# Routed experts as three single-pass products of split operands, with the tokens stationary

**Trace summary.** One profiled execution on the slowest core, in us unless ns is written; L12 is line 12 of the kernel. 1 busy time (PEld: TensorE's weight loads), 2 busy tenths in 40 slices (PEclk: granted clock), 3 DMA queues, 4 the chain that ended last, 5 costly groups with the idle time before them and its releaser, 6 DMA issues. The chain is left out here.

```text
span 1783.7 us, 26437 instructions
## 1 busy us (share of the span) xinstructions
PE 1621.7 (91%) x8992; PEld 1102.7 (62%) x8992; DVE 901.7 (51%) x2056; ACT 827.9 (46%) x1008; POOL 573.9 (32%) x829
## 2 busy tenths in 40 slices
PE   5979989889998899988974889999999999999986
PEld 4753347633476334763323777878888888888875
DVE  4874339953389533894443665763212212212356
ACT  2557745577455775558751423342222222222353
POOL 0004420144300443005431454556334434444110
PEclk8989999999999999999996999999999999999998
DMA  9110000400003000032005363435688888796695
GB/s 365 60 48 1 0 1 1 85 11 0 2 1 83 13 0 0 1 83 50 13 20 123 119 210 139 172 136 191 164 260 214 202 251 216 203 265 162 179 269 138
DMA packets 89052, 198.57 MB, mean 111 GB/s; under 512 B 13055, under 2 KB 13183, under 8 KB 87024
## 3 DMA queue, kind: packets, MB, share of 16 engines
q1 hardware_dynamic: 61424, 135.52, 22.0%
q0 software_dynamic: 27520, 61.61, 16.7%
HBM read 130.25 MB, written 77.79 MB: 117 GB/s over the span
## 5 line engine op out<-in xcount | busy, mean ns | idle before, releaser
L515 ACT ACTIVATE probs<-ps_att,tau_sb 128x1024 f32<-128x1024 f32 (+1 forms) x320 | 338.9, 1116 | 115.0 <-PE ps_att L425 114.4
L337 POOL TENSOR_TENSOR probs<-probs,tri 128x128 f32<-128x128 f32 x512 | 227.2, 468 | 376.8 <-ACT probs L515 375.2
L450 PE MATMUL ps_att<-probs,v_now 128*33 128x512 f32 (+3 forms) x1536 | 281.9, 495 | 0.4
L753 DVE COPY sums<-ps_att 33x512 f32<-33x512 f32 x128 | 88.0, 687 | 224.9 <-PE ps_att L450 222.9
L425 PE MATMUL ps_att<-qT,kT 128*128 (+4 forms) x768 | 166.4, 337 | 30.9 <-ACT probs L515 25.7
L1124 POOL DMA_INDIRECT tok<-pair,cell x128 | 135.7, 1060 | 144.2 <-DVE cell L1548 107.6
L69 PE MATMUL ps_ffn<-hT_now,weights 128*128 128x512 f32 x384 | 170.5, 444 | 6.5 <-DVE prod_sh L1491 5.8
L450 PEld LDWEIGHTS ps_att<-probs,v_now 128*33 128x33 f32 x1536 | 76.7, 111 | 154.0 <-issue 125.9
L69 PE MATMUL ps_att<-weights,hT_hi 128*128 128x512 f32 x384 | 164.2, 428 | 7.6 <-issue 5.4
L1168 POOL DMA_INDIRECT acc<-y,tok_tab x64 | 101.3, 1583 | 205.9 <-DMA acc<-y,tok_tab 146.9
L425 PEld LDWEIGHTS ps_att<-qT,kT 128*128 (+1 forms) x768 | 62.5, 99 | 163.5 <-issue 104.9
(11 more groups left out here) (183 smaller groups left out, 2862.5 us busy)
## 6 DMA issues: line engine op xcount, KB each, us to landing
w_gu<-in_L_ffn_Wg SPq DMA_DIRECT2D x64, 256.0 KB, 3.1
w_gu<-in_L_ffn_Wu SPq DMA_DIRECT2D x64, 256.0 KB, 3.8
w_d<-in_L_ffn_Wd SPq DMA_DIRECT2D x64, 256.0 KB, 5.0
hT<-hT_route SPq DMA_DIRECT2D x7, 2048.0 KB
hT_now<-hT POOLq DMA_DIRECT2D x7, 2048.0 KB, 10.0
xb<-in_L_attn_x SPq DMA_DIRECT2D x4, 2048.0 KB, 10.9
out<-att POOLq DMA_DIRECT2D x16, 512.0 KB, 6.1
h<-h_sh SPq DMA_DIRECT2D x8, 1024.0 KB, 5.1
```

The source lines that it names most:

```text
L337: last = pool.tensor_tensor(block_at, block_at, tri[:], ALU.mult)
L450: last = pe.matmul(ps[s * ODD:s * ODD + VW, BANK_SUM + f, col:col + n * P], v_now[:, slot, s, kb, :], probs[:, (2 * g + s) % GROUPS, at:at ...
L515: act.activation(probs[:, i % GROUPS, 0:width], ps[:, (i % 2) * GB:(i % 2 + 1) * GB, :].rearrange("p a b -> p (a b)")[:, 0:width], ACT.Exp ...
L753: dve.tensor_copy(sums[rows, f * BANK:(f + 1) * BANK], ps[rows, BANK_SUM + f, :]).then_inc(sums_done, 1)
```

**Starting point.**

| what | value |
|---|---|
| time, median of 3 (lowest to highest) | 1788.91 us (1787.6 to 1797.14) |
| the profiled execution | 1785.72 us, span 1783.7 us |
| granted TensorE clock over the span | 0.963 |
| busy: TensorE, weight load, VectorE, ScalarE, GpSimd | 91%, 62%, 51%, 46%, 32% |
| from 1250 to 1650 us: VectorE copies and products of 128x512, mean of one | 0.69 us |
| there: ScalarE casts of 128x512; its silu of 128x128; VectorE's product of 128x128 | 0.62 us; 0.28 us; 0.29 us |
| there: TensorE's wait ahead of the gate and up products, all experts | 1.8 us |
| ScalarE's activation of 128x1024, mean over the kernel | 1.12 us |
| weight loads of 256 KB, median from issue to landing | 3.1, 3.8 and 5.0 us |

**Computes.**

```python
xb = jnp.zeros((E, CAP, Dx), x.dtype).at[eid, pos].set(flat[tok], mode='drop')   # E = 64, CAP = 128, Dx = 512
h = jax.nn.silu(jnp.einsum('ecd,edh->ech', xb, Wg)) * jnp.einsum('ecd,edh->ech', xb, Wu)   # h = 128
yb = jnp.einsum('ech,ehd->ecd', h, Wd)
y = yb[eid, jnp.minimum(pos, CAP - 1)] * (w * valid)[:, None]
out = jnp.zeros((N, Dx), x.dtype).at[tok].add(y)
```

**Change tried.** Each operand of the routed products is split into a high part, rounded to the single-pass type, and the rest, and each product becomes three single-pass ones (high by high, high by low, low by high). The tokens' transposed rows are now the stationary operand, and gate and up together the moving one, 256 columns wide, so their weights lie side by side in SBUF. The product of gate and up then comes out with tokens on the partitions and is transposed on TensorE before the down product. ScalarE makes the high parts and VectorE the low ones, of the rows, of the three weights (the low part in the place of the loaded weight) and of the transposed products. There are three weight slots and three result buffers in place of four, the down product stands at offset 6, an expert starts every 4.75 ticks, and the last sums are 13 ticks apart in place of 15. `mm3` is the helper that the shared experts use.

```diff
-    e_at = [E0 + 9 * e // 2 for e in range(NE)]
-    C0 = e_at[-1] + 32
-    C_EVERY, LEAD = 15, 16
+    e_at = [E0 + 19 * e // 4 for e in range(NE)]
+    C0 = e_at[-1] + 33
+    C_EVERY, LEAD = 13, 16
...
-        SLOTS, XG, YS = 4, GT, 4
+        SLOTS, XG, YS = 3, GT, 3
+        with ExitStack() as loading:
+            lb = lambda n, s, d: loading.enter_context(nc.sbuf_tensor(n, s, d))
+            w_gu = [lb(f"w_gu{s}", [P, KC, 2, F], F32) for s in range(SLOTS)]
+            w_d = [lb(f"w_d{s}", [P, C], F32) for s in range(SLOTS)]
         with ExitStack() as experts:
-            w_gu = [eb(f"w_gu{s}", [P, 2, KC, F], F32) for s in range(SLOTS)]
-            w_d = [eb(f"w_d{s}", [P, C], F32) for s in range(SLOTS)]
+            gu_lo = [eb(f"gu_lo{s}", [P, KC, 2 * F], F32R) for s in range(SLOTS)]
+            wd_lo = [eb(f"wd_lo{s}", [P, C], F32R) for s in range(SLOTS)]
+            gu_hi = [eb(f"gu_hi{s}", [P, KC, 2 * F], F32R) for s in range(2)]
+            wd_hi = eb("wd_hi", [P, C], F32R)
...
@@ SyncE, load_weights @@
-                    sp.dma_start(w_gu[s][:, i], w[e].rearrange("(p k) f -> p k f", p=P)).then_inc(w_in[s], DMA)
+                    sp.dma_start(w_gu[s][:, :, i, :], w[e].rearrange("(p k) f -> p k f", p=P)).then_inc(w_in[s], DMA)
...
-                for e in expert_at(k, 5):
+                for e in expert_at(k, 8):
                     if e + SLOTS < NE:
                         load_weights(e + SLOTS)
...
@@ TensorE @@
             def expert_hidden(e):
                 pe.wait_ge(xT_done, e + 1)
-                pe.wait_ge(w_in[e % SLOTS], (e // SLOTS + 1) * 3 * DMA)
+                pe.wait_ge(gu_lo_done, e + 1)
                 if e:
-                    pe.wait_ge(prod_e_done, e)
-                for i in range(2):
-                    for kc in range(KC):
-                        last = pe.matmul(ps[:, BANK_GU, i * P:(i + 1) * P], w_gu[e % SLOTS][:, i, kc, :],
-                                         xT[e % 2][:, kc * P:(kc + 1) * P], start=(kc == 0 and i == 0),
-                                         stop=(kc == KC - 1 and i == 1), skip_group_check=True)
+                    pe.wait_ge(aT_done, e)
+                for kc in range(KC):
+                    c = slice(kc * P, (kc + 1) * P)
+                    last = mm3(pe, ps[:, BANK_GU, 0:2 * F], xT_hi[:, c], xT_lo[:, c], gu_hi[e % 2][:, kc, :],
+                               gu_lo[e % SLOTS][:, kc, :], kc == 0, kc == KC - 1)
                 last.then_inc(e_ready, 1)
+            def transpose_products(e):
+                pe.wait_ge(prod_e_done, e + 1)
+                pe.transpose(ps[:, BANK_GU, 2 * F:3 * F], prod_e[:], ident[:]).then_inc(aT_psum, 1)
             def expert_down(e):
-                pe.wait_ge(prod_e_done, e + 1)
+                pe.wait_ge(aT_done, e + 1)
+                pe.wait_ge(wd_lo_done, e + 1)
...
-                pe.matmul(ps[:, BANK_Y, :], aT_e[e % 2][:], w_d[e % SLOTS][:], start=True, stop=True).then_inc(y_psum, 1)
+                mm3(pe, ps[:, BANK_Y, :], aT_hi_e[:], aT_lo_e[:], wd_hi[:], wd_lo[e % SLOTS][:], True, True
+                    ).then_inc(y_psum, 1)
...
                 for e in expert_at(k, 4):
+                    transpose_products(e)
+                for e in expert_at(k, 6):
                     expert_down(e)
...
@@ ScalarE, by tick @@
+                for e in expert_at(k, 0):
+                    rows_hi(e)
                 for e in expert_at(k, 2):
                     gate_e(e)
+                    if e + 1 < NE:
+                        weights_hi(e + 1)
                 for e in expert_at(k, 4):
+                    products_hi(e)
+                for e in expert_at(k, 6):
                     take_y(e)
+                    if e + 1 < NE:
+                        down_hi(e + 1)
...
@@ VectorE, by tick @@
                 for e in expert_at(k, 0):
-                    copy_rows(e)
+                    rows_lo(e)
                 for e in expert_at(k, 2):
                     products_e(e)
+                    if e + 1 < NE:
+                        weights_lo(e + 1)
+                for e in expert_at(k, 4):
+                    products_lo(e)
+                for e in expert_at(k, 6):
+                    if e + 1 < NE:
+                        down_lo(e + 1)
...
@@ one split, ScalarE then VectorE; the others are of the same form @@
+            def weights_hi(e):
+                act.wait_ge(w_in[e % SLOTS], (e // SLOTS + 1) * 3 * DMA)
+                if e >= 2:
+                    act.wait_ge(e_ready, e - 1)
+                act.copy(gu_hi[e % 2][:].rearrange("p k f -> p (k f)"), w_gu[e % SLOTS][:].rearrange("p k i f -> p (k i f)")
+                         ).then_inc(gu_hi_done, 1)
+            def weights_lo(e):
+                dve.wait_ge(gu_hi_done, e + 1)
+                dve.tensor_tensor(gu_lo[e % SLOTS][:].rearrange("p k f -> p (k f)"),
+                                  w_gu[e % SLOTS][:].rearrange("p k i f -> p (k i f)"),
+                                  gu_hi[e % 2][:].rearrange("p k f -> p (k f)").bitcast(F32), ALU.subtract
+                                  ).then_inc(gu_lo_done, 1)
```

More of the change, by code:

```diff
@@ L945, in ffn_block @@
             cell_f = rb("cell_f", [P, PICKS], F32)
-        SLOTS, XG, YS = 4, GT, 4
+        SLOTS, XG, YS = 3, GT, 3
[3 more added lines that the diff above has]
+            w_d = [lb(f"w_d{s}", [P, C], F32) for s in range(SLOTS)]
         with ExitStack() as experts:
             eb = lambda n, s, d: experts.enter_context(nc.sbuf_tensor(n, s, d))
-            w_gu = [eb(f"w_gu{s}", [P, 2, KC, F], F32) for s in range(SLOTS)]
-            w_d = [eb(f"w_d{s}", [P, C], F32) for s in range(SLOTS)]
+            gu_lo = [eb(f"gu_lo{s}", [P, KC, 2 * F], F32R) for s in range(SLOTS)]
+            wd_lo = [eb(f"wd_lo{s}", [P, C], F32R) for s in range(SLOTS)]
+            gu_hi = [eb(f"gu_hi{s}", [P, KC, 2 * F], F32R) for s in range(2)]
+            wd_hi = eb("wd_hi", [P, C], F32R)
             y = [eb(f"y{s}", [P, C], F32) for s in range(YS)]
-            xT = [eb(f"xT{s}", [P, C], F32) for s in range(2)]
+            xT_hi, xT_lo = (eb(n, [P, C], F32R) for n in ("xT_hi", "xT_lo"))
             xg = [h2[:, s, :] for s in range(XG)]
-            silu_e = [eb(f"silu_ex{s}", [P, P], F32) for s in range(2)]
-            aT_e = [eb(f"aT_ex{s}", [P, P], F32) for s in range(2)]
+            silu_e, prod_e = eb("silu_ex", [P, P], F32), eb("prod_ex", [P, P], F32)
+            aT_hi_e, aT_lo_e = (eb(n, [P, P], F32R) for n in ("aT_hi_ex", "aT_lo_ex"))
         AS = 3
@@ L996, in ffn_block @@
             sem(n) for n in ("x_psum", "xT_done", "e_ready", "silu_e_done", "prod_e_done", "y_psum", "y_done"))
+        xT_hi_done, gu_hi_done, wd_hi_done, gu_lo_done, wd_lo_done, aT_psum, aT_hi_done, aT_done = (
+            sem(n) for n in ("xT_hi_done", "gu_hi_done", "wd_hi_done", "gu_lo_done", "wd_lo_done", "aT_psum_ex",
+                             "aT_hi_done", "aT_done_ex"))
         acc_in, beside_in, acc_out = [sem(f"acc_in{s}") for s in range(AS)], two("beside_in"), [sem(f"acc_out{s}") for s in range(AS)]
@@ L1181, in _ @@
                         gather(e + XG)
-                for e in expert_at(k, 7):
+                for e in expert_at(k, 9):
                     add(e)
@@ L1263, in down @@
                 if hc == 0 and g == LAST and t == 3:
-                    pe.wait_ge(prod_e_done, NE)
+                    pe.wait_ge(aT_done, NE)
                 if t == 0:
@@ L1381, in take_out, with rows_hi, down_hi, products_hi @@
                 act.copy(out[:, t % 2, :], ps[:, bank_d(g, t), :]).then_inc(out_done, 1)
+            def rows_hi(e):
+                act.wait_ge(x_psum, e + 1)
+                if e:
+                    act.wait_ge(e_ready, e)
+                act.copy(xT_hi[:], ps[:, BANK_X, :]).then_inc(xT_hi_done, 1)
+            def weights_hi(e):
[4 more added lines that the diff above has]
+                         ).then_inc(gu_hi_done, 1)
+            def down_hi(e):
+                if e:
+                    act.wait_ge(y_psum, e)
+                act.copy(wd_hi[:], w_d[e % SLOTS][:]).then_inc(wd_hi_done, 1)
             def gate_e(e):
                 act.wait_ge(e_ready, e + 1)
-                if e >= 2:
-                    act.wait_ge(prod_e_done, e - 1)
-                act.activation(silu_e[e % 2][:], ps[:, BANK_GU, 0:P], ACT.Silu).then_inc(silu_e_done, 1)
+                if e:
+                    act.wait_ge(prod_e_done, e)
+                act.activation(silu_e[:], ps[:, BANK_GU, 0:F], ACT.Silu).then_inc(silu_e_done, 1)
+            def products_hi(e):
+                act.wait_ge(aT_psum, e + 1)
+                if e:
+                    act.wait_ge(y_psum, e)
+                act.copy(aT_hi_e[:], ps[:, BANK_GU, 2 * F:3 * F]).then_inc(aT_hi_done, 1)
             def take_y(e):
@@ L1428, in _ @@
                     top_exps(r)
+                for e in expert_at(k, 0):
+                    rows_hi(e)
```

(35 more changed lines are left out.)

**Forecast.** TensorE was taken to set the pace where the experts run. Its shorter work gave -24 us over 64 experts, against 6 us charged for stalls; likeliest 1771 us, 1752 to 1808 in 8 of 10.

**After the run.** Change in run time: +1.9%.

The kernel became slower: 1827.56 us (median of 4, 1823.73 to 1830.35) against 1793.03 us before on the same chip, a ratio of 1.019 with a 95% interval of 1.0146 to 1.0235. The profiled execution spans 1827.0 us against 1783.7.

The account below looks back on a forecast made before the run.

Parts of the forecast that it names:

- chain of additions: Scatter-adds, one after another, mostly wait for the one before; part of the case for 1813 us, slower given 0.23.
- An expert costs TensorE 0.37 us less: Routed experts' products: gate and up -0.34 us, down -0.17, new transpose +0.14; 64 experts give -24 us.
- TensorE sets the pace, so its cost counts almost in full: Where experts run, TensorE's products follow one another, waiting 1.8 us in 400, so nearly all its saving shows.
- I charge 6 us for stalls: Expert stage: 6 us of waits charged, with ScalarE and VectorE at some 70 to 75% of a 6 us period.
- The way to the other side: 512 B load pieces, serial scatter-adds and three slots make an expert 6.7 us, the kernel 1813 us; slower 0.23.

**Why the prediction was wrong.**

**The main cause.** The forecast was 1771 us, with 1752 to 1808 as its range and faster as its likeliest side; measured were 1827.56. The change made the kernel 34.5 us slower because TensorE now waits in the stage of the experts: 43.3 us in 446.5, where it waited 1.9 in 400.9. The larger part of the loss is weights that come too late with three slots. A fourth slot brought the ratio to the kernel before from 1.019 to 1.0055 and the stage from 446.5 to 419.6 us, of which 18.4 us were waits and 8.5 us TensorE's own passes, which the lower clock had stretched. Without loads after the second expert the ratio was 1.0035, with the same waits left over. Those come to 24.9 us in the stage. They stand behind the splits in the engines' fixed order: 13.1 us were left where the splits of the weights and the single chain of additions were taken away too.

**"An expert costs TensorE 0.37 us less", 24 us in all: held, in its main terms.** Gate and up take 1.43 us (1.45 forecast), down 0.70 (0.69), the new transpose 0.11 (0.14). In a kernel with a fourth slot, the splits of the weights left out and the additions spread over two tables, TensorE's busy time over the stage was about 18 us below that of before for the same ticks. The remaining 6 us were not traced; passes that restart after a wait are spaced 0.3 us and more in place of 0.23, which may account for part.

**"TensorE sets the pace, so its cost counts almost in full": the step that failed.** It was true of the kernel before, where TensorE was idle for 1.9 us of the stage. The change laid the experts out at some 6 us each (6.26 before), and put between TensorE's steps a chain through ScalarE and VectorE in a fixed order. An expert took 446.5 / 64 = 6.98 us.

**"I charge 6 us for stalls": the term that was missized.** It should have been 43, and some 8.5 us more for the clock, whose granted share fell as low as 0.90 over 50 us, around the longest waits, where it had been 1.00. I read the new load of ScalarE and VectorE as a share (70 to 75%) and took that for room. The measured shares in the stage are lower still, 234 and 228 us of 446, and yet TensorE waits: with a fixed order it matters what stands ahead of a small step when TensorE needs it, not the share. A small split of 0.3 us behind a weight split and a shared unit's three steps cost 1.3 to 1.4 us each time. With that split alone moved ahead the ratio stayed at 1.0184, as the waits moved to the next step, the low part of the rows.

**The way to the other side was named, and underrated.** The forecast had shorter pieces, additions one after another and three slots in place of four as the strongest way to be slower: 6.7 us for an expert and 1813 us. The slots and the pieces it got right. With the loads in pieces of 2 KB again, and nothing else changed, the ratio was 1.0103, and the loads landed 0.3 to 0.7 us sooner. The Trainium skill (DMA: Bandwidth & Descriptors, Specifications) names 512 B as the least transfer for line rate, which these pieces just meet; the measurement, in a stage where the DMA engines are some 76% busy, has them later all the same. What the forecast did not see is why three slots are few. A load waits for a down product, ScalarE waits for that load one expert ahead of its use, and the steps of the expert in hand queue behind. In the first of these waits ScalarE came for the load some 6.4 us after SyncE had begun to issue it (1295.18 to 1301.6). So a load that takes 10.6 to 12.5 us, as three did beside the 2 MB loads of the shared experts' tokens, stops TensorE (5.2, 5.2 and 3.4 us), and so does one of 4.8 to 5.4 us that SyncE issues late, behind a store of the shared experts in its own order (2.2, 1.9 and 0.5 us). In the kernel before, the three slowest loads of a down weight took as long, 12.2, 10.3 and 9.7 us, beside the same 2 MB loads, and TensorE waited for none of them: the slots had hidden them. That the 2 MB loads are what makes them slow was not tested. The medians in the table of the kernel before, 3.1 to 5.0 us, were no measure of this.

**The chain of additions**, the third part of that way, was not what made this kernel slow: ScalarE waited for it 0.8 us of 400 here. It is the next limit. With four slots and the splits of weights left out it held ScalarE for 83 us of 400 and the ratio was 1.0043; with the additions spread over two tables as well it was 0.9972.

**What stays open.** Even that last kernel, with part of the work left out, is not clearly faster than before; and two tables alone brought the kernel before to 0.9959, so that beside it no gain from TensorE's own work is seen in the time. 13 us of waits remain in its stage, and behind it the 18 ticks that moved ahead, 12 us, gave back only 7 (122.2 us against 129.0). TensorE's busy time there fell by 11 us (98.0 against 109.4), so the rest went into idle time. Neither was taken apart further. Nor is it settled how pieces and slots share the loss: the pieces alone gave back 0.9% and the fourth slot alone 1.35%, while leaving out the loads gave back only 1.55%, so the two seem to overlap.

**What to carry to other kernels.**

Where one engine is full and the others follow in a fixed order, price a change by the longest chain of steps between two of its instructions, with the worst landing of a load in it, not by busy shares and medians; a buffer given up for the change is part of its price. Before counting on a shorter period, look for every loop that runs at nearly the old one: here late loads, the order of the splits and the chain of additions lay so close together that lifting one, or two, uncovered another. A load that is waited for by an engine other than its user stops everything that stands behind it there.

**What the runs showed of the hardware.**

- Loads of 256 KB in pieces of 512 B landed in 4.0, 4.5 and 5.4 us (median), the same loads with gate and up in pieces of 2 KB in 3.3, 4.2 and 5.1, in two kernels that differ in this layout alone. SyncE's own time to issue gate and up was 0.55 and 0.63 us at 512 B, 0.33 and 0.43 at 2 KB.
- A single-pass product of 256 columns starts every 0.12 us (twelve in 1.43 us, their weight loads beside them), against 0.23 for 512 columns.
- Against the kernel with a fourth slot, taking nearly all weight loads away (DMA share 0.47 in place of 0.80) changed neither the regular waits of TensorE nor the time by more than the intervals of the runs (1.0035 against 1.0055).
- Beside each of the three 2 MB loads, a load of 256 KB took 9.7 to 12.2 us in the kernel before, where the median in the stage was 4.8.
